# Contiguous block moves, a separate last head, and a new order of the last 80 steps in an eight-core attention and MLP layer

**Profiler page.** One profiled execution on the slowest core, in us unless ns is written; L12 is line 12 of the kernel. 1 busy time (PEld: TensorE's weight loads), 2 busy tenths in 40 slices (PEclk: granted clock), 3 DMA queues, 4 the chain that ended last, 5 costly groups with the idle time before them and its releaser, 6 DMA issues.

```text
span 291.6 us, 5476 instructions; the slowest of 8 cores (290.3 to 291.6 us)
## 1 busy us (share of the span) xinstructions
PE 285.2 (98%) x1805; PEld 259.4 (89%) x1805; DVE 219.8 (75%) x491; ACT 187.7 (64%) x392; POOL 172.4 (59%) x192
## 2 busy tenths in 40 slices
PE   7999999999999999999999999999999999999895
PEld 7989998898989898989898998989898989899894
DVE  4894663687789687868787787778776878587694
ACT  2687656547857575767657775858485847577562
POOL 1477829637577957195828683667548553647511
PEclk9999999999999999999999999999999999999999
DMA  6969223606463637263724454374625351515511
GB/s 191 233 168 133 19 73 89 165 0 158 128 155 84 152 91 179 59 146 97 160 84 124 130 137 116 76 178 115 141 67 148 84 134 36 125 42 141 139 30 72
DMA packets 25468, 33.54 MB, mean 115 GB/s; under 512 B 4832, under 2 KB 21856, under 8 KB 25312
## 3 DMA queue, kind: packets, MB, share of 16 engines
q1 hardware_dynamic: 22944, 25.45, 34.2%
q0 software_dynamic: 2496, 7.74, 12.0%
HBM read 12.20 MB, written 0.52 MB: 44 GB/s over the span
## 4 chain that ended last, share of the span: by engine, by line
PE 90%; SPq 4%; DVE 1%; issue 1%; DMA 1%; ACT 1%; DVEq 0%; POOL 0%; POOLq 0%; ACTq 0%
PE ps L578 85%; SPq L470 4%; PE ps L587 2%; PE ps L727 2%; DMA xq_eg_or_moved<-blocks_or_down_raw 1%; PE ps L592 1%; PE ps L604 1%; DVE acc_y L1029 1%; ACT up_or_pT L753 0%; ACT prob_or_up_raw L840 0%; DVE up_or_pT L1008 0%; DVE blocks_or_down_raw L999 0%; DVE up_or_pT L1006 0%; PE ps L596 0%; DVEq L166 0%
## 5 line engine op out<-in xcount | busy, mean ns | idle before, releaser
L504 POOL TENSOR_TENSOR w_lo<-w_raw_or_others,w_hi 128x512 fp32r<-128x512 f32 x32 | 41.6, 1301 | 37.3 <-ACT w_hi L753 37.2
L504 POOL TENSOR_TENSOR up_or_pT<-xq_eg_or_moved,up_or_pT 128x512 fp32r<-128x512 f32 (+2 forms) x42 | 41.9, 1020 | 33.9 <-ACT up_or_pT L753 33.7
L840 ACT ACTIVATE prob_or_up_raw<-ps,neg_max 128x256 f32<-128x256 f32 (+1 forms) x64 | 50.5, 789 | 14.0 <-DVE neg_max L985 13.8
L985 DVE CUSTOM_DVE_ANT_0 ps<-ps,mask 128x256 f32<-128x256 f32 (+1 forms) x64 | 52.3, 836 | 6.2 <-PE ps L578 5.2
L504 POOL TENSOR_TENSOR up_or_pT<-down_or_moved,up_or_pT 128x512 fp32r<-128x512 f32 (+2 forms) x42 | 42.1, 1015 | 18.5 <-ACT up_or_pT L753 18.3
L753 ACT ACTIVATE qk_hi<-ps 128x512 fp32r<-128x512 f32 x48 | 28.3, 596 | 25.6 <-PE ps L578 24.3
L939 DVE TENSOR_TENSOR qk_lo<-ps,qk_hi 128x512 fp32r<-128x512 f32 x32 | 22.1, 690 | 26.1 <-ACT qk_hi L753 26.0
L578 PE MATMUL ps<-w_lo,xT_hi 128*128 128x256 f32 x128 | 37.4, 292 | 0.0
L578 PE MATMUL ps<-xT_hi,w_hi 128*128 128x512 f32 x92 | 36.4, 395 | 0.0
L578 PE MATMUL ps<-w_hi,xT_lo 128*128 128x256 f32 x128 | 36.3, 284 | 0.0
L578 PE MATMUL ps<-xT_hi,w_lo 128*128 128x512 f32 x92 | 36.2, 394 | 0.0
(11 more groups left out here) (122 smaller groups left out, 647.2 us busy)
## 6 DMA issues: line engine op xcount, KB each, us to landing
xq_eg_or_moved<-blocks_or_down_raw SPq DMA_DIRECT2D x128, 80.0 KB, 2.5
down_or_moved<-blocks_or_relu SPq DMA_DIRECT2D x112, 80.0 KB, 2.1
w_raw_or_others<-w POOLq DMA_DIRECT2D x28, 256.0 KB, 3.8
w_raw_or_others<-w SPq DMA_DIRECT2D x4, 256.0 KB, 7.4
prob_or_up_raw<-up_w SPq DMA_DIRECT2D x2, 512.0 KB, 8.8
blocks_or_down_raw<-down_w SPq DMA_DIRECT2D x1, 1024.0 KB, 5.4
acc_y<-x_own SPq DMA_DIRECT2D x2, 256.0 KB, 3.6
w_raw_or_others<-x SPq DMA_DIRECT2D x2, 256.0 KB, 6.2
```

The lines of the kernel that those rows point to most:

```text
L504: return pool.tensor_tensor(dst, raw, high.bitcast(F32), ALU.subtract)
L840: act.activation(prob_at(i), sc_cols(i), ACT.Exp, bias=neg_max[:, at:at + 1], scale=-1.0, accum_out=prob_sum[:, at:at + 1]).then_inc(s_exp, 1)
L985: dve.tensor_tensor_reduce(out=sc_cols(i), in0=sc_cols(i), in1=mask[:, S - 2 * P * (i + 1):S], scale=1.0, scalar=MASKED, op0=ALU.add, op1= ...
```

**Starting point.**

| what | value |
|---|---|
| time, median of 3 runs | 293.75 us (292.96 to 293.86) |
| profiled execution, span of the slowest core | 291.6 us |
| PE busy | 285.2 us (98%) |
| DVE, ACT, POOL busy | 219.8, 187.7, 172.4 us |
| share of PE in the chain that ended last | 90% |
| share of SP's move issues (L470) in that chain | 4% |
| granted TensorE clock, mean of core 2 | 1.000 |
| move of an ordinary head | 80 KB, 2.5 or 2.1 us from issue to landing |

**Reference program.**

```python
B, S, D, H, HD, INTER = 4, 1024, 256, 16, 128, 1024       # all float32
xn = layernorm(x)
q, k, v = (xn @ Wq, xn @ Wk, xn @ Wv)                      # 16 heads of 128
scores = where(causal, q @ k.T * HD ** -0.5, -inf)
attn = (softmax(scores) @ v).reshape(B, S, H * HD) @ Wo
h = square(relu(xn @ up_w))
y = h @ down_w + (xn @ expert_weight) * top2(xn @ gate_w).sum(-1)
out = x + attn + layernorm(y) * ln_gamma + ln_beta
```

**Change tried.** The order of the columns within a block buffer changes, so that a move is one stretch of 640 elements (2,560 bytes) per partition instead of two of 320; `flip` writes and `moved_of` reads with strides to match. The last head gets a target buffer of its own (`moved_last`), its first four part tiles lie in the buffers of `xT` (used last by the `v` steps), and its output parts have their own buffer (`oT_last`). The turning by TensorE is gone: all tiles of the last head are flipped and moved. The last 80 steps have a new order.

```diff
@@ -35,7 +35,7 @@
 SC = [0, 2]
 OUT_BANK = 6
 LAST_BANKS = (1, 0)
-TURNED = 2
+APART = 4
 SMALL_BANK = 2
 TAIL = NT - 2
 GROUP = 32
@@ -103,19 +103,21 @@
 EPILOGUE = [
-    ("part", -3, 0, None), ("scores", -1, 0, None), ("v", -1, 1, 3), ("scores", -1, 1, None), ("wo", -4, 0, 5), ("pv", -3, 0, None),
-    ("exp", -1, 0, None), ("part", -3, 1, None), ("part", -3, 2, None), ("scores", -1, 2, None), ("part", -3, 3, None), ("exp", -1, 1, None),
-    ("flip", -1, 1, None), ("pv", -3, 1, None), ("scores", -1, 3, None), ("pv", -3, 2, None),
-    ("exp", -1, 2, None), ("flip", -1, 2, None), ("pv", -3, 3, None), ("part", -3, 4, None), ("part", -3, 5, None),
-    ("exp", -1, 3, None), ("flip", -1, 3, None), ("moves", -1, 0, None), ("v", -1, 2, 4), ("pv", -3, 4, None), ("wo", -4, 1, 0),
-    ("pv", -3, 5, None), ("pv", -3, 6, None), ("out", -3, 0, None), ("part", -2, 0, None), ("part", -2, 1, None), ("v", -1, 3, 1),
-    ("part", -2, 2, None), ("turn", -1, 0, 7), ("turn", -1, 1, 5), ("wo", -3, 0, 3), ("part", -2, 3, None), ("pv", -2, 0, None),
-    ("part", -2, 4, None), ("pv", -2, 1, None), ("part", -2, 5, None), ("pv", -2, 2, None), ("wo", -3, 1, 2), ("weights", -1, 3, None),
-    ("part", -1, 0, 7), ("pv", -2, 3, None), ("pv", -2, 4, None), ("part", -1, 1, 5), ("pv", -2, 5, None), ("pv", -2, 6, None),
-    ("out", -2, 0, None), ("pv", -1, 0, None), ("pv", -1, 1, None), ("part", -1, 2, None), ("part", -1, 3, None), ("wo", -2, 0, 6),
-    ("wo", -2, 1, 7), ("pv", -1, 2, None), ("part", -1, 4, None), ("pv", -1, 3, None), ("part", -1, 5, None), ("pv", -1, 4, None),
-    ("pv", -1, 5, None), ("pv", -1, 6, None),
-    ("out", -1, 0, None), ("out", -1, 1, None), ("wo", -1, 0, 3), ("wo", -1, 1, 2), ("wo", -1, 2, 5), ("wo", -1, 3, 7),
+    ("pv", -4, 3, None), ("wo", -5, 1, 7), ("exp", -2, 3, None), ("weights", -2, 3, None), ("pv", -4, 4, None),
+    ("pv", -4, 5, None), ("scores", -1, 0, None), ("flip", -2, 3, None), ("part", -3, 0, None), ("exp", -1, 0, None),
+    ("pv", -4, 6, None), ("out", -4, 0, None), ("v", -1, 0, 4), ("scores", -1, 1, None), ("scores", -1, 2, None),
+    ("part", -3, 1, None), ("flip", -1, 0, None), ("part", -3, 2, None), ("exp", -1, 1, None), ("pv", -3, 0, None),
+    ("flip", -1, 1, None), ("wo", -4, 0, 7), ("part", -3, 3, None), ("exp", -1, 2, None), ("pv", -3, 1, None),
+    ("part", -3, 4, None), ("scores", -1, 3, None), ("flip", -1, 2, None), ("part", -3, 5, None), ("moves", -1, 0, None),
+    ("flip", -1, 3, None), ("exp", -1, 3, None), ("pv", -3, 2, None), ("pv", -3, 3, None), ("wo", -4, 1, 7), ("out", -3, 0, None),
+    ("v", -1, 1, 5), ("pv", -3, 4, None), ("part", -2, 0, None), ("pv", -3, 5, None), ("pv", -3, 6, None), ("v", -1, 2, 0),
+    ("part", -2, 1, None), ("part", -2, 2, None), ("v", -1, 3, 2), ("wo", -3, 0, 3), ("part", -2, 3, None), ("pv", -2, 0, None),
+    ("part", -2, 4, None), ("pv", -2, 1, None), ("pv", -2, 2, None), ("part", -2, 5, None), ("wo", -3, 1, 4), ("pv", -2, 3, None),
+    ("pv", -2, 4, None), ("part", -1, 0, None), ("weights", -1, 3, None), ("part", -1, 1, None), ("pv", -2, 5, None),
+    ("pv", -2, 6, None), ("out", -2, 0, None), ("part", -1, 2, None), ("part", -1, 3, None), ("pv", -1, 0, None),
+    ("pv", -1, 1, None), ("part", -1, 4, None), ("wo", -2, 0, 2), ("pv", -1, 2, None), ("part", -1, 5, None), ("pv", -1, 3, None),
+    ("pv", -1, 4, None), ("pv", -1, 5, None), ("out", -1, 0, None), ("out", -1, 1, None), ("pv", -1, 6, None), ("wo", -2, 1, 6),
+    ("wo", -1, 0, 7), ("wo", -1, 1, 3), ("wo", -1, 2, 4), ("wo", -1, 3, 5),
 ]
@@ -127,7 +129,7 @@
     for period in range(-6, HEADS + 3):
         for kind, ahead, i, bank in PERIOD:
             n = period + ahead
-            if not 0 <= n < HEADS or (kind, n, i) == ("flip", HEADS - 1, 0):
+            if not 0 <= n < HEADS :
                 continue
             if kind == "v":
@@ -185,7 +187,8 @@
         up_pt = sb("up_or_pT", [P, 4096], F32R)
         up_hi, up_lo = (up_pt[:, a:a + KT * INTER].rearrange("p (k n) -> p k n", k=KT) for a in (0, KT * INTER))
         pT_hi, pT_lo = (up_pt[:, a:a + 3 * OWN].rearrange("p (r n) -> p r n", r=3) for a in (0, 3 * OWN))
-        oT_hi, oT_lo = up_pt[:, 6 * OWN:7 * OWN], up_pt[:, 7 * OWN:8 * OWN]
+        oT_last = sb("oT_last", [P, 2, OWN], F32R)
+        oT = [(up_pt[:, 6 * OWN:7 * OWN], up_pt[:, 7 * OWN:8 * OWN]), (oT_last[:, 0, :], oT_last[:, 1, :])]
         v_tail = sb("v_tail_or_eg_raw", [P, 2, 2 * 2 * P])
@@ -197,7 +200,8 @@
         down = sb("down_or_moved1", [P, 2 * IT * D], F32R)
         down_hi, down_lo = (down[:, a:a + IT * D].rearrange("p (i n) -> p i n", i=IT) for a in (0, IT * D))
         blocks = [blocks0, blocks1]
-        moved = [xq_eg[:, 0:SEEN].bitcast(F32), down[:, 0:SEEN].bitcast(F32)]
+        moved_last = sb("moved_last", [P, SEEN])
+        moved = [xq_eg[:, 0:SEEN].bitcast(F32), down[:, 0:SEEN].bitcast(F32), moved_last[:, :]]
         last_sum = blocks0[:, 0:D]
         relu = blocks1[:, 0:4 * 512].rearrange("p (a b) -> p a b", a=4)
         up_raw = prob[:, 0:KT * INTER].rearrange("p (k n) -> p k n", k=KT)
@@ -271,28 +274,30 @@
         def blocks_of(n, gs, t):
-            tiles = blocks[n % 2][:, :].rearrange("p (b t j) -> p t b j", t=SLOTS, j=GROUP)
-            return tiles[:, slice(slot_of(gs[0], t), slot_of(gs[-1], t) + 1, max(1, slot_of(gs[-1], t) - slot_of(gs[0], t))), :, :]
+            tiles = blocks[n % 2][:, :].rearrange("p (b t r j) -> p t r b j", b=GROUPS, r=2, j=GROUP)
+            return tiles[:, slice(slot_of(gs[0], t), slot_of(gs[-1], t) + 1, max(1, slot_of(gs[-1], t) - slot_of(gs[0], t))), :, :, :]
+
+        def place(n):
+
+            return 2 if n == HEADS - 1 else n % 2
         def moved_of(n, kt):
             g = kt // 2
             first = slot_of(g, g)
-            tile = moved[n % 2].rearrange("p (r a t j) -> p r a t j", r=2, t=SLOTS, j=GROUP)[:, kt % 2, :, first:first + QT - g, :]
+            tile = moved[place(n)].rearrange("p (a t r j) -> p r a t j", a=GROUPS, r=2, j=GROUP)[:, kt % 2, :, first:first + QT - g, :]
             return tile.rearrange("p a t j -> p t a j")
         def move(n, m):
             a, b = divmod(m, GROUPS)
-            source = blocks[n % 2][GROUP * a:GROUP * (a + 1), :].rearrange("p (r b w) -> p r b w", r=2, b=GROUPS)
-            target = moved[n % 2][GROUP * b:GROUP * (b + 1), :].rearrange("p (r a w) -> p r a w", r=2, a=GROUPS)
-            seen = slice(slot_of(1, 1) * GROUP if n == HEADS - 1 else 0, SLOTS * GROUP)
-            return target[:, :, a, seen], source[:, :, b, seen]
+            source = blocks[n % 2][GROUP * a:GROUP * (a + 1), :].rearrange("p (b w) -> p b w", b=GROUPS)
+            target = moved[place(n)][GROUP * b:GROUP * (b + 1), :].rearrange("p (a w) -> p a w", a=GROUPS)
+            return target[:, a, :], source[:, b, :]
         def wait_last_blocks(engine):
-            engine.wait_ge(s_flip, 4 * (HEADS - 1) + 3)
-            engine.wait_ge(s_pv, pv_count(HEADS - 3, TAIL))
+            engine.wait_ge(s_flip, 4 * HEADS)
         def qk_out(h, u, parts):
@@ -326,8 +331,11 @@
         def v_out(p, u, parts):
             return parts[p % 2][:, 2 * u:2 * u + 2, :].rearrange("p t c -> p (t c)")
-        def parts(kt, lo):
-
+        def parts(n, kt, lo):
+
+            if n == HEADS - 1 and kt < APART:
+                at = kt % 2 * OWN
+                return [t[:, kt // 2, at + lo:at + OWN] for t in (xT_hi, xT_lo)]
             return [t[:, kt % 3, lo:OWN] for t in (pT_hi, pT_lo)]
         def by_slot(part):
@@ -375,6 +383,10 @@
             for made, count in ((s_xq, by_act), (s_xq_pool, 2 * KT - by_act)):
                 if count:
                     engine.wait_ge(made, count)
+
+        def oT_of(n):
+
+            return oT[n == HEADS - 1]
         def out_piece(n, i):
@@ -693,14 +705,6 @@
                     mm.then_inc(s_sc, 1)
                     for b in here:
                         free[b] = (s_exp, 4 * n + i + 1)
-                elif kind == "turn":
-
-                    take(where)
-                    pe.wait_ge(s_exp, 4 * n + QT)
-                    for t in range(QT):
-                        mm = pe.transpose(bank(where, t * P, P), prob_at(t)[:, i * P:(i + 1) * P], ident[:, :])
-                    mm.then_inc(s_turned, 1)
-                    free[where] = (s_ptlo, lo_count(n, i))
                 elif kind == "pv":
                     h = slice((n % 2) * P, (n % 2 + 1) * P)
                     last = n == HEADS - 1
@@ -711,11 +715,12 @@
                     pieces = [(LAST_BANKS[0], 0, OWN // 2), (LAST_BANKS[1], OWN // 2, OWN)] if last else [(OUT_BANK, 0, OWN)]
                     if i < TAIL:
                         pe.wait_ge(s_ptlo_pool if lo_by_pool(n, i) else s_ptlo, lo_count(n, i))
+                        first = P * (i // 2)
                         for b, lo, hi in pieces:
                             lo = max(lo, BLOCK * i)
                             if lo < hi:
```

(37 more changed lines are left out.)

**Effect.** Change in run time: +0.79%.

The changed kernel took 295.5 us (median of 6 runs, 295.14 to 296.12) against 293.49 us for the kernel before; the ratio is 1.0079 (95% interval 1.0068 to 1.0089). It is 2.0 us slower, where 1.8 us of gain had been forecast.

The account below looks back on a forecast made before the run. TensorE, busy 98% of the span, was taken to bound the kernel, leaving only the last 20 us to win. 0.9 + 0.8 + 0.6 + 0.3 - 0.4 - 0.3 = 1.9 us, 1.8 taken: 292.0 us, range 290.9 to 293.5.

Parts of the forecast that it names:

- The turnings give back 0.9 us: Last head, near the end: taking its eight turnings off TensorE was to save 0.9 us, counted with their overlap.
- the 0.6 us wait for them vanishes: Last head: TensorE's wait for the second turned tile of head 15 was to go with the turning, gaining 0.6 us.
- A move in one stretch is issued in about 0.5 us: SP's 16 moves of head 14: issue falls from 0.64 us to near an output store's 0.44, taking off some 3 us.
- the 0.8 us wait for head 14 vanishes: TensorE's wait for a low part of head 14, ending a chain of SP issues and landing, was to go: 0.8 us gained.
- 0.3 us of new waiting for the last head: First pv of the last head, now needing all its moves, ready at 279 to 280 us: 0.3 us charged.
- Filling two gaps of the tail gives 0.3 us: Tail: gaps of 0.29 and 0.26 us, partly filled by head 14's product from behind the last pv step, gain 0.3 us.
- the two additions of head 14's product in front of the last ones cost 0.4 us: Tail on DVE: the moved product puts its two additions, 0.88 us, before the last ones; 0.4 us charged.
- The outcome on the other side: Late last-head moves and slower flips block ACT, delaying head 14: 3 us of waits, 294.9 us; chance of slower 0.09.

**Why the forecast of a gain was wrong.**

**The main cause: TensorE has two new waits near the end.** On the changed kernel's cores they are 1.0 to 2.4 us before the pv of head 14 and 0.9 to 1.3 us before the pv of head 15, 1.9 to 3.7 us together, against 0.6 us (1.4 us on the slowest core) before. The first is made by the new order of the steps: with the order of before in the changed kernel it is absent. With one step of the order moved, the moves of head 14 started sooner and the last weights split early in a buffer of their own, the kernel took 293.73 us, a ratio of 1.0007 (0.9989 to 1.0024) to the kernel before. These three edits together undo the loss, to within the 0.7 us that the interval leaves open. They do not bring the gain.

The account of core 7, from the traces, for the start of the last four pv matmuls (285.20 before, 285.93 after, 0.73 later): waits of 3.2 us instead of 0.6, +2.6; turnings gone, about -0.9; an output product of head 14 moved behind that point, -0.7; a wait of 0.3 us in the last head gone. That gives +0.7. From there to the last store's issue it takes 2.79 us (288.72 less 285.93) instead of 2.38, +0.4.

- *The turnings give back 0.9 us, and the 0.6 us wait for them vanishes.* Right: both are gone. But the turnings were also cover. They gave the last head's first tiles without its moves. With the order of before and the turnings dropped, TensorE waited 2.1 to 2.8 us for those moves and the kernel took 296.31 us. And their parts read PSUM; the parts now read SBUF.
- *A move in one stretch is issued in about 0.5 us, some 3 us sooner for the 16 moves of head 14, so that the 0.8 us wait for head 14 vanishes.* This step failed. An issue takes 0.591 us instead of 0.597 (0.575 instead of 0.586 on half of the cores), and the 16 issues take 10.5 to 11.5 us instead of 10.7 to 12.0; the output store, at 0.44 us, was no measure for it. The layout alone left the time at 293.77 us (0.9995, 0.998 to 1.0011). The moves of head 14 even started 0.4 to 1.6 us later, as DVE's last flip now stood behind additions and a maximum of other heads, and TensorE came to that pv sooner. The wait grew to 1.0 to 2.4 us.
- *The size of that term was misread too.* Of the eight cores before, only the slowest had the 0.8 us wait, behind one issue of 2.05 us among SP's moves of head 14. Its span was 291.6 us and the next core's 291.3, so in the time of the slowest core the wait was worth about 0.3 us there.
- *The order itself was not read for the engines that follow the same list.* Moving "part of head 14" ahead of the third v eviction costs TensorE nothing on its own list, but ACT and DVE walk the list in order: the eviction stood behind a part that waited for a DMA, 0.61 us on DVE in the chain. With both v evictions ahead the kernel took 294.62 us; with the third alone ahead, 294.6 us.
- *0.3 us of new waiting for the last head.* Too small. The estimate of when the first part is split (279 to 280 us) was about right. What was missed first is that the part's subtraction on DVE runs beside POOL's subtraction for the last weights: 1.70 us instead of 0.69. With both v evictions ahead and the last flip of head 14 earlier, splitting the weights early brought the subtraction to 0.69 us, the wait from 0.9 to 0.2 us on all cores, and the time from 294.95 to 294.05 us. The Trainium skill, "SBUF — State Buffer", section "SBUF: two separate sides", says that a VectorE instruction with two SBUF inputs and a GpSimd instruction that reads SBUF take a shared port pair exclusively, for the whole instruction; by that rule the later one would wait out the earlier, and the trace agrees: 1.70 us is 0.69 plus most of POOL's 1.27. What was missed second is that the moves themselves come too late once TensorE is on time: in the kernel of 293.73 us, with no POOL subtraction in the way, the wait is 0.7 to 1.3 us.

The trace of the kernel before already held this price, where POOL and DVE split the `up` weights at its start (core 2):

```profile
20.05 1.29 POOL L504 TENSOR_TENSOR up_or_pT<-prob_or_up_raw,up_or_pT 128x512 fp32r<-128x512 f32 x1
20.11 1.78 DVE L921 TENSOR_TENSOR up_or_pT<-prob_or_up_raw,up_or_pT 128x512 fp32r<-128x512 f32 x1
```

On six cores DVE takes 1.77 or 1.78 us there; on the other two DVE takes 0.69 us and POOL 1.89 or 1.90 us instead.

- *Not in the sum at all: the clock.* On core 0 the 1.84 us wait is followed by 3.4 us at half the granted clock, about 1.7 us of work. Mean clocks of 0.994 or less were on 7 of 48 cores of the changed kernel, on 23 of 40 with the old order (wait 2.1 to 2.8 us), on 14 of 32 with the early split of the weights alone (first wait 2.6 to 3.2 us on six cores), on none of 80 with both evictions ahead (waits of 1.3 to 1.6 us), and on 2 of 376 of the kernel before. The clocks are those of all executions, the waits those of the one that was profiled. So low clocks come more often with longer waits, but no run shows what decides on which core. In the changed kernel the median core is 1.2 us slower (292.5 against 291.3 us in the kernel with the layout alone, which is as fast as the one before). The slowest core of an execution, at 293.7 us, is 0.4 us above the slowest one with a higher clock, so the clock is the smaller part of the 2.0 us. The Trainium skill, "TensorE: Matmul & The Clock Gate", section "What's actually happening", names these two levels, 1.2 and 2.4 GHz, and sets them by how busy the engine has been; the rows agree with the two levels.
- *Filling two gaps of the tail gives 0.3 us, and the two additions of head 14's product in front of the last ones cost 0.4 us.* The cost was right: the tail takes 2.79 instead of 2.38 us on core 7. The gain was larger than put: the stretch ahead of the tail loses the 0.7 us of the product.

The outcome on the other side had been put at 294.9 us, by late moves of the last head, slower flips and ACT blocked in order. Blocking in order was real, but on the part of head 14, and the flips kept their 0.67 us.

Not tried: holding back the last head's moves until head 14's have landed. In the changed kernel they start at 270.3 to 271.1 us, while the last moves of head 14 are still under way, and those of head 14 issued after 269 us take 2.3 to 2.9 us to land (medians of the eight cores). In the three kernels with the old order the last head's moves start at 271.2 us or later and those of head 14 take 2.1 us on every core, even where the layout and the buffers are the new ones. So the last head's moves, which the new order starts earlier, seem to delay this landing by 0.2 to 0.8 us; no run separates that from the rest of the first wait. The cause of the second long issue on SP stays open.

**What to carry to other kernels.**

Where several engines walk one list of steps, a step moved for one of them moves for all: after a change of order, read for each engine which step stands behind one that waits for a DMA. Before work is taken off the busiest engine, ask what it covered; 0.9 us of turning on TensorE had kept 2 us of waiting away. Before a wait is counted as a gain, see on how many cores it stands: the time is that of the slowest of all. And a wait near 2 us on TensorE should be priced with what the clock may take after it.

**What the runs showed that was not expected.**

- A DVE subtraction with both inputs in SBUF took 1.70 us instead of 0.69 beside one on POOL (1.27 us). No flip, with one input in SBUF, took more than 0.72 us in the same trace, with POOL busy 58% of the span.
- The number of pieces in a block move hardly matters to SP: on the same core 0.591 us for one stretch per partition, 0.597 us for two.
- A half-clock stretch of some 3.4 us came after a wait of 1.8 us on one core and not on others (core 2 waited 2.4 us in the profiled execution and kept its clock).
- SP's issues of head 14 have one long one, mostly of 1.0 to 2.3 us, in nearly every trace, and a second one near 262 us on six cores after an edit that did not touch SP's instructions.
